# Order of the low-rank layer's chunks, and where the operands of the second attention are made

**Profile.** The page is one execution under the profiler, slowest core; times in us unless marked ns, Lnnn a source line. Parts: engine busy times, 40 slices in busy tenths (PEclk is TensorE's granted clock), DMA queues, the critical chain, the costliest instruction groups (busy, mean ns, idle before and its releaser), DMA issues. The chain is left out here.

```text
span 1044.4 us, 18136 instructions
## 1 busy us (share of the span) xinstructions
PE 926.0 (89%) x6702; PEld 465.0 (45%) x6702; DVE 703.4 (67%) x1537; ACT 585.1 (56%) x1118; POOL 229.1 (22%) x515
## 2 busy tenths in 40 slices
PE   5237999999999999889999788995899999999898
PEld 3212333333327776556777444553333333333554
DVE  7978999998415655666474384446989999841542
ACT  2334777878746665223767423343368788884332
POOL 4551333222110012410010140113022222221100
PEclk9655999999979999999999899997599999998999
DMA  4151112100011000000000100005211110000000
GB/s 106 53 159 32 33 33 94 32 3 3 2 35 77 1 1 1 2 1 1 1 2 1 47 11 20 1 1 173 69 34 32 33 33 2 3 2 1 1 21 20
DMA packets 23871, 30.68 MB, mean 29 GB/s; under 512 B 5840, under 2 KB 16464, under 8 KB 23504
## 3 DMA queue, kind: packets, MB, share of 16 engines
q1 hardware_dynamic: 23784, 29.54, 9.6%
HBM read 21.79 MB, written 7.34 MB: 28 GB/s over the span
## 5 line engine op out<-in xcount | busy, mean ns | idle before, releaser
L1389 DVE TENSOR_REDUCE negmax<-side_ps 128x2 f32<-128x1024 f32 (+3 forms) x256 | 286.0, 1169 | 26.9 <-PE side_ps L1277 26.1
L1462 ACT ACTIVATE probs<-score_ps 128x512 f32<-128x512 f32 (+2 forms) x360 | 177.3, 566 | 49.5 <-PE score_ps L1312 47.9
L1462 ACT ACTIVATE probs_lent<-score_ps 128x512 f32<-128x512 f32 (+2 forms) x280 | 140.4, 573 | 61.5 <-PE score_ps L1312 60.7
L1312 PE MATMUL score_ps<-q_stack,k_stack 54*128 54x512 bf16 (+3 forms) x768 | 168.1, 350 | 5.7 <-ACT probs_lent L1462 2.0
L1277 PE MATMUL side_ps<-k_stack,q_stack 54*128 54x512 bf16 (+3 forms) x768 | 136.3, 364 | 7.3 <-DVE negmax L1389 6.5
L1973 DVE SCALAR_TENSOR_TENSOR x<-banks,share,x 128x128 f32<-128x128 f32 x256 | 71.9, 345 | 75.0 <-PE banks L1924 74.1
L1924 PEld LDWEIGHTS banks<-w_moe,square 128*128 128x128 f32 x768 | 100.4, 191 | 46.5 <-issue 41.3
L1924 PE MATMUL banks<-w_moe,square 128*128 128x128 f32 x768 | 101.6, 275 | 0.8 <-DVE x L1973 0.4
L1909 PE MATMUL banks<-xT_first,w_moe 128*128 128x512 f32 x192 | 99.7, 605 | 0.0
L1312 PEld LDWEIGHTS score_ps<-q_stack,k_stack 54*128 54x128 bf16 x768 | 54.2, 96 | 94.3 <-ACT probs L1462 38.7
L1335 PE MATMUL sums_ps<-probs,v_tok 128*9 128x512 f32 (+3 forms) x848 | 91.7, 513 | 1.0 <-ACT sums L1452 0.8
(11 more groups left out here) (279 smaller groups left out, 1371.4 us busy)
## 6 DMA issues: line engine op xcount, KB each, us to landing
parts_rot<-probs_lent SPq DMA_DIRECT2D x4, 768.0 KB, 3.7
q_stack<-rows SPq DMA_DIRECT2D x192, 2.0 KB
parts_ali<-probs_lent SPq DMA_DIRECT2D x4, 768.0 KB, 3.9
w_pair<-w_pair SPq DMA_DIRECT2D x1, 2561.0 KB, 8.7
w_moe<-w_moe SPq DMA_DIRECT2D x1, 1540.0 KB, 6.7
q_stack<-parts_rot SPq DMA_DIRECT2D x16, 96.0 KB
k_stack<-parts_rot SPq DMA_DIRECT2D x16, 96.0 KB
q_stack<-parts_ali SPq DMA_DIRECT2D x16, 96.0 KB
```

The lines of the kernel that those rows point to most:

```text
L1312: last = pe.matmul(score_slot(m)[:, at:at + b - a], k_stack[own(s), first + kt * P:first + (kt + 1) * P], q_stack[own(s), first + a:first ...
L1389: last = dve.tensor_reduce(negmax[:, :, pair, first:first + step * (len(segments) - 1) + 1:step], bank[:, :, 0:len(segments) * n_keys * P] ...
L1462: act.activation(probs_of(g, i)[:, j, 0:w], score_slot(m)[:, 0:w], ACT.Exp).then_inc(exp_done.sem, 1)
```

**Timings so far.**

| what | value |
|---|---|
| time, three runs | 1052.87 us median (1047.44 to 1053.01) |
| the profiled execution | 1046.96 us, its span 1044.4 us |
| busy over the span | TensorE 89%, VectorE 67%, ScalarE 56%, GpSimd 22% |
| 605 to 620 us (recurrence, first norms) | TensorE 11.44 of 15.00 us busy |
| first products of the layer (logits) | start at 620.67 us, after VectorE's four additions and norms from 609.59 us on |
| 640 to 660 us (steps of the layer) | TensorE 20.00 of 20.00 us busy, granted clock 1.00 |
| 705 to 715 us (operands) | TensorE 5.07 of 10.00 us busy, granted clock 0.83 |
| 735 to 745 us (head of the attention) | TensorE 7.76, VectorE 8.87 of 10.00 us busy, granted clock 0.50 |
| first row of maxima sent to the stacks | 735.66 us; first score 741.5 us; first exponential 742.58 us |
| 755 to 775 us (attention) | TensorE 19.61 of 20.00 us busy, granted clock 0.82 |

**Task.**

```python
def layernorm(x): ...                       # mean and variance over the 128 features
x = x + _L1_attn_a_ref(layernorm(x), ...)   # linear recurrence over the batch axis
x = x + _L1_ffn_ref(layernorm(x), ...)      # low-rank layer: router, top 2 of 8, relu(wi x + B(A x)), wo
x = x + _L1_attn_b_ref(layernorm(x), w_attn, w_proj)
x = x + _L1_ffn_ref(layernorm(x), ...)

def _L1_attn_b_ref(x, w_attn, w_proj):      # 16 heads of 8 features, per batch, causal
    q, k, v = jnp.split(x @ w_attn.T, 3, axis=-1)
    ...
    att = jnp.einsum('bhqd,bhkd->bhqk', q, k) * (1.0 / math.sqrt(D))
    att = jax.nn.softmax(att + bias[None], axis=-1)
    y = jnp.einsum('bhqk,bhkd->bhqd', att, v)
    return y.transpose(0, 2, 1, 3).reshape(B, T, C) @ w_proj.T
```

**Change tried.** The layer takes chunks in the order 0, 1, 2, 3. Each chunk's norm for the attention comes two steps earlier than before (turned at the second step of the next chunk instead of the fourth). q, k and v of chunk 0 are made after steps 6, 7 and 8 of the layer, those of chunk 1 after steps 10, 11 and 12, in the transposition bank; ScalarE writes an fp32 copy beside the high part, and VectorE takes the rest from that copy. Stores of both and the load of group 0 follow within the stage. Chunk 2 and chunk 3 are made in the attention's head: TensorE takes products of chunk 2 ahead of the third item of its list, transposes the norm of chunk 3 ahead of the sixth, and takes the products of chunk 3 ahead of the eighth; GpSimd takes the root and the rests, VectorE scales chunk 3 after three side items. Three slots of the probabilities' ring are lent instead of two.

```diff
@@ -1342,8 +1347,8 @@
 
             pe.wait_ge(fixed.sem, fixed.at(16 * stacks.fixed))
             for n, item in enumerate(PE_ORDER):
-                if n == TAIL_TURN:
-                    tail.turn(pe, score_ps)
+                if n in tail.PE_AT:
+                    tail.step_pe(pe, tail.PE_AT.index(n), score_ps)
...
@@ -1425,7 +1430,9 @@
                                              ALU.mult)
                 return last
 
-            for item in SIDE_ORDER:
+            for n, item in enumerate(SIDE_ORDER):
+                if n == tail.DVE_AT:
+                    tail.scale(dve)
                 side(item)
...
@@ -1534,6 +1541,8 @@
                     early.root(pool)
                 else:
                     split_batch(item[1])
+                    if item[1] == 0:
+                        tail.lows(pool)
                     if early and early.bo is not None and 0 <= item[1] - BIAS_FROM < CHUNKS:
                         early.add_bias(pool, item[1] - BIAS_FROM)
...
 PAIRED = CHUNK // BATCH
 HALF_CW = CW // BATCH
...
 class PlainOperands:
 
...
+    SLOTS = 3
+    USES = "qkv"
 
...
         self.stacks, self.v_tok = stacks, v_tok
-        self.turned = core.counted("op_qk_turned", CHUNKS)
-        self.vps_ready = core.counted("op_v_product_ready", CHUNKS)
-        self.v_ready = core.counted("op_v_ready", CHUNKS)
+        self.vps_ready = core.counted("op_v_product_ready", CHUNKS // BATCH)
+        self.turned = core.counted("op_qk_turned", CHUNKS // BATCH)
+        self.v_ready = core.counted("op_v_ready", CHUNKS // BATCH)
...
+        self.normed = flat[:, 10 * CW:11 * CW].rearrange("p (j d) -> p j d", j=CHUNK)
+
+    def part(self, c, i, n):
+        return self.parts[:, c % 2, n if i == 0 else 2 * PARTS - 1 - n, :]
+
+    def rows(self, pe, c, i, bank):
+        return pe.matmul(bank, field(self.weights, W_ALI, self.USES[i]), self.xT[:, c * CW:(c + 1) * CW], start=True,
+                         stop=True)
+
+    def values(self, pe, c, bank):
         for j in range(CHUNK):
             t = CHUNK * c + j
-            last = pe.matmul(self.v_bank(c)[:, j * P:(j + 1) * P], self.xT[:, t * P:(t + 1) * P],
-                             field(self.weights, W_ALI, "v"), start=True, stop=True)
-        last.then_inc(self.vps_ready.sem, 1)
+            last = pe.matmul(bank[:, j * P:(j + 1) * P], self.xT[:, t * P:(t + 1) * P], field(self.weights, W_ALI, "v"),
+                             start=True, stop=True)
+        return last
+
+    def use_pe(self, pe, c, i):
+        self.shared.wait_empty(pe, (self.USES[i], c))
+        bank = self.shared.turn_ps[:, :]
+        last = self.rows(pe, c, i, bank) if i < 2 else self.values(pe, c, bank)
+        last.then_inc(self.shared.turn_filled.sem, 1)
+
+    def use_act(self, act, c, i):
+        self.shared.wait_filled(act, (self.USES[i], c))
+        bank = self.shared.turn_ps[:, :]
+        if i < 2:
+            self.wait_low(act, c, i)
+            act.mul(self.full[:, i, :], bank, self.scale if i == 0 else 1.0).then_inc(self.high_ready.sem, 1)
+            act.mul(self.part(c, i, 0), bank, self.scale if i == 0 else 1.0).then_inc(self.shared.turn_copied.sem, 1)
+            return
+        if c == 0:
+            act.wait_ge(self.ones_set.sem, self.ones_set.at(1))
+        act.copy(self.v_of(c), bank.rearrange("p (j g d) -> p j g d", j=CHUNK, d=DH)
+                 ).then_inc(self.shared.turn_copied.sem, 1)
+
+    def wait_low(self, act, c, i):
+        if c >= 1:
+            act.wait_ge(self.low_ready.sem, self.low_ready.at(2 * (c - 1) + i + 1))
+
+    def v_of(self, c):
+        b, t0 = divmod(CHUNK * c, SEQ_TILES)
+        return self.v_tok[:, b * HEADS:(b + 1) * HEADS, t0:t0 + CHUNK, 0:DH].rearrange("p h j d -> p j h d")
 
     def set_ones(self, pool):
         pool.memset(self.v_tok[:, :, :, DH:DH + 1], 1.0).then_inc(self.ones_set.sem, 1)
 
-    def rest_of(self, dve, c):
-        for i in range(2):
-            dve.wait_ge(self.high_ready.sem, self.high_ready.at(2 * c + i + 1))
-            if c >= 1:
...
+    def rest_dve(self, dve, c, i):
+        dve.wait_ge(self.shared.turn_copied.sem, self.shared.copied_at[self.USES[i], c])
+        if c >= 1:
+            dve.wait_ge(self.low_ready.sem, self.low_ready.at(2 * (c - 1) + i + 1))
+        dve.tensor_tensor(self.rest[:, i, :], self.full[:, i, :], self.part(c, i, 0),
+                          ALU.subtract).then_inc(self.rest_ready.sem, 1)
+
+    def middle(self, act, c, i):
+        act.wait_ge(self.rest_ready.sem, self.rest_ready.at(2 * c + i + 1))
+        act.copy(self.part(c, i, 1), self.rest[:, i, :]).then_inc(self.middle_ready.sem, 1)
 
     def low_of(self, pool, c):
         for i in range(2):
             pool.wait_ge(self.middle_ready.sem, self.middle_ready.at(2 * c + i + 1))
-            pool.tensor_tensor(self.parts[:, c % 2, self.place(i, 2), :], self.rest[:, i, :],
-                               self.parts[:, c % 2, self.place(i, 1), :], ALU.subtract).then_inc(self.low_ready.sem, 1)
+            pool.tensor_tensor(self.part(c, i, 2), self.rest[:, i, :], self.part(c, i, 1),
+                               ALU.subtract).then_inc(self.low_ready.sem, 1)
+
...
+    def load_first(self, sp):
+        for s in self.stored:
+            sp.wait_ge(s.sem, s.at(16))
+        load_stacks(self.core, sp, 0, self.stacks)
 
     def store(self, sp, c):
-        if c == CHUNKS // BATCH:
-            for s in self.stored:
-                sp.wait_ge(s.sem, s.at(16))
-            load_stacks(self.core, sp, 0, self.stacks)
-        if c != self.LAST:
-            self.store_parts(sp, c)
-
-    def store_parts(self, sp, c):
-        sp.wait_ge(self.high_ready.sem, self.high_ready.at(2 * c + 2))
         sp.wait_ge(self.low_ready.sem, self.low_ready.at(2 * c + 2))
         sp.dma_start(self.stacks.parts[:, :, c * CW:(c + 1) * CW].rearrange("a p n -> p a n"),
                      self.parts[:, c % 2, :, :]).then_inc(self.stored[c % 2].sem, 16)
...
+    PE_AT, DVE_AT = (2, 5, 7), 3
+    FIRST, LAST = CHUNKS // BATCH, CHUNKS - 1
+
+    def __init__(self, operands, norm):
+        core = operands.core
+        self.operands, self.norm, self.core = operands, norm, core
+        self.rooted = core.counted("tail_rooted", 1)
+        self.step = core.counted("tail_root_step", 5)
+        self.normed_ready = core.counted("tail_normed_ready", 1)
+        self.turned = core.counted("tail_normed_turned", 1)
+        self.xT_ready = core.counted("tail_xT_ready", 1)
+        self.normed = operands.normed
+
+    def step_pe(self, pe, step, banks):
+        op = self.operands
+        if step == 1:
+            pe.wait_ge(self.normed_ready.sem, self.normed_ready.at(1))
+            pe.wait_ge(op.high_ready.sem, op.high_ready.at(2 * self.FIRST + 1))
+            for j in range(CHUNK):
+                last = pe.transpose(banks[:, 0, j * P:(j + 1) * P], self.normed[:, j, :], self.core.ident)
+            last.then_inc(self.turned.sem, 1)
+            return
+        c = self.FIRST if step == 0 else self.LAST
+        if step == 2:
+            pe.wait_ge(self.xT_ready.sem, self.xT_ready.at(1))
+            pe.wait_ge(op.v_ready.sem, op.v_ready.at(1))
+        for i in range(2):
+            last = op.rows(pe, c, i, banks[:, i, :])
+        last.then_inc(op.turned.sem, 1)
+        op.values(pe, c, banks[:, 2, :]).then_inc(op.vps_ready.sem, 1)
 
     def wait_read(self, pe):
-        pass
+        op = self.operands
+        pe.wait_ge(op.v_ready.sem, op.v_ready.at(2))
+
+    def scale(self, dve):
+        norm, c = self.norm, self.LAST
...
+        dve.wait_ge(self.rooted.sem, self.rooted.at(1))
+        for j, t in enumerate(norm.tiles[c]):
+            last = dve.tensor_scalar(self.normed[:, j, :], self.core.x[:, t, :], norm.moments[:, c, j, 0:1],
+                                     norm.rstd[:, c, j:j + 1], ALU.subtract, ALU.mult)
+        last.then_inc(self.normed_ready.sem, 1)
+
+    def chunk_act(self, act, c, banks):
+        op, n = self.operands, c - self.FIRST
+        act.wait_ge(op.turned.sem, op.turned.at(n + 1))
+        act.wait_ge(op.stored[c % 2].sem, op.stored[c % 2].at(16))
+        for i in range(2):
+            scale = op.scale if i == 0 else 1.0
+            if n:
+                act.wait_ge(op.rest_ready.sem, op.rest_ready.at(2 * c))
+            act.mul(op.full[:, i, :], banks[:, i, :], scale)
+            act.mul(op.part(c, i, 0), banks[:, i, :], scale).then_inc(op.high_ready.sem, 1)
+        act.wait_ge(op.vps_ready.sem, op.vps_ready.at(n + 1))
+        act.copy(op.v_of(c), banks[:, 2, :].rearrange("p (j g d) -> p j g d", j=CHUNK, d=DH)
+                 ).then_inc(op.v_ready.sem, 1)
 
     def copies(self, act, banks):
-        self.operands.middles(act, CHUNKS - 1)
+        op = self.operands
+        self.chunk_act(act, self.FIRST, banks)
+        for i in range(2):
+            op.middle(act, self.FIRST, i)
+        act.wait_ge(self.turned.sem, self.turned.at(1))
```

(127 more changed lines are left out.)

26 lines of the change are left out of this document (12 added, 14 removed).

**Estimate beforehand.** TensorE was taken to bound the layer's steps, then a chain of small operations the attention's start. An attention 5 to 6 us earlier, mostly given back in the head, led to 1051.5 us, range 1043 to 1060 us; no full sum is given.

**Outcome.** Change in run time: +1.0%.

The kernel after takes 1059.00 us (median of 10 executions, 1057.36 to 1063.92), beside 1051.28 us for the kernel before on the same chip (10 executions, 1038.28 to 1053.67). The ratio is 1.0103, 95% interval 1.0073 to 1.0134: slower by about 10.8 us (7.7 us by the medians). A second comparison on another chip gave 1.0112 (1.0053 to 1.0172).

What follows compares the result with a forecast made beforehand.

Steps and rivals of the forecast that it cites:

- the wait between the layer's last products and the attention's first could shrink: Between layer and attention: the change takes batch 1's work out of the 21 us from 699.62 to 720.99 us.
- its chain: From the end of chunk 1's low parts to the attention's first side product: 10.3 us, as in the kernel before.
- the attention would start 5 to 6 us earlier: At the attention's first side product: it comes at about 715 to 716 us, for 720.99 us before.
- The low parts of chunk 1: Ahead of the attention: they end at about 707 us at the latest, 705 us if they slip in sooner.
- 5.2 us of products in the loop: In the layer's full loop: q, k and v of two chunks, overlapped about 2.6 us each, lengthen it by about 5.2 us.
- 3.3 us of later logits: At the layer's start: chunk 1 in second place makes the first logits wait for the recurrence's second half, estimated 3.3 us.
- the head gives back 3 to 9 us: In the attention's head: TensorE's insertions between side items starve VectorE, losing 3 us at full clock, 9 us at half.
- The scaling: In the attention's head: the transposes and a scaling were put at 1.1 us together.
- the first exponential would come between 3 us earlier and 4 us later: After the attention's head: its time against the kernel before, with TensorE nearly full from there on.
- The store of chunk 3: Ahead of the maxima's rows in the queue: its low parts end 18 to 21 us after the start, about when rows are due.
- the strongest way to be slower: In the attention's head: it starves at half clock and the late store holds the rows; the kernel ends near 1059 us.

**Why the prediction missed.**

The main cause of the measured outcome is the work on batch 1 in the attention's head. In the kernel after it takes 31.2 us from the first side product to the first score, for 20.6 us before (31.0 and 20.8 us in second profiles). With that work left out it takes 20.9 us, and the kernel as a whole takes 1048.38 us, ratio 0.9976 (0.9945 to 1.0006) to the kernel before, for 1059.00 us and 1.0103 with it. The timeline of the kernel after shows where the 10.6 us lie; "x" counts instructions, the bracket is the idle time ahead and what ended it. First one row of the kernel before, in which seven reductions follow each other without a wait:

```profile
721.51 8.01 DVE L1389 TENSOR_REDUCE negmax<-side_ps 128x2 f32<-128x1024 f32 x7
```

The kernel after:

```profile
725.38 2.36 DVE L1394 TENSOR_REDUCE negmax<-side_ps 128x2 f32<-128x1024 f32 x2 [1.59 <-PE side_ps L1282]
...
725.70 3.78 PE L2975 MATMUL score_ps<-xT,ali 128*128 128x512 f32 x4
...
729.27 1.82 PE L2981 MATMUL score_ps<-ali,xT 128*128 128x128 f32 x8
...
731.45 1.23 DVE L1394 TENSOR_REDUCE negmax<-side_ps 128x2 f32<-128x1024 f32 x1 [3.72 <-PE side_ps L1282]
...
732.59 2.91 DVE L3085 TENSOR_SCALAR probs_lent<-x,moments,rstd 128x128 f32<-128x128 f32 x4
...
735.19 14.45 SPq L3039 DMA_DIRECT2D parts_ali<-probs_lent  x2
...
738.52 3.25 PE L2975 MATMUL score_ps<-xT,ali 128*128 128x512 f32 x4
...
743.20 2.49 DVE L1401 TENSOR_REDUCE negmax<-side_ps 128x2 f32<-128x256 f32 x4 [3.17 <-PE side_ps L1282]
...
746.97 2.26 POOL L3029 TENSOR_TENSOR probs_lent<-probs_lent 128x512 bf16<-128x512 f32 x2
...
749.20 0.21 DVE L1384 COPY rows<-side_ps 48x128 bf16<-48x128 bf16 x1
...
749.68 4.88 SPq L1561 DMA_DIRECT2D q_stack<-rows  x6
...
755.76 0.30 PE L1315 MATMUL score_ps<-masks 64*128 64x128 bf16 x2 [0.16 <-DMA q_stack<-rows]
```

VectorE's reductions set the pace of the head. TensorE's products of chunk 2 leave it idle for 3.72 us, those of chunk 3 for 3.17 us, and scaling chunk 3 takes 2.91 us of its own time: 9.8 of the 10.6 us. How the loss divides among the three is read from this trace alone. The rows of maxima then go out at 749.68 us, 14.0 us later than before, and the first score follows them.

Point by point:

- **That the wait between the layer's last products and the attention's first could shrink** was right, and so was its chain: from the end of chunk 1's low parts to the first side product 10.3 us were forecast and 10.4 us came. This hand-over fell from 21.4 to 6.8 us.
- **That the attention would start 5 to 6 us earlier** was the first step that failed. The low parts of chunk 1 were to end at 705 to 707 us and ended at 714.14 us. (With the 10.3 us of the chain even the forecast's own figures give 715 to 717 us, that is 3 to 6 us earlier.) The forecast lengthened the way ahead by 8.5 us: 5.2 us of products in the loop and 3.3 us of later logits.

  From the stage's start to the layer's last products it took 19.1 us more (107.5 and 126.6 us; 16.8 us more in the second profile). Of the 19.1 us, 2.6 are the later logits. Products account for 6.3 us and waits for 2.7 us, as read where the granted clock stayed at 1.00 in the steps: with chunk 2's products moved ahead of the first side item the steps took 75.1 us for 66.1. The other 7.5 us go with the clock, 3.0 us between the logits and the first choice and 4.5 us in the steps (79.6 for 75.1): it was 0.69 up to the first choice and 0.94 in the steps, for 0.89 and 1.00 before, and the logits' products took 3.55 us for 2.01.

  So two terms were left out, the clock and the waits. Of the waits 2.2 us are TensorE's for the norm, which now comes two steps earlier: 1.10 us behind a scaling of four tiles that took 1.11 us, and 0.78 and 0.34 us behind two that took 2.78 us while GpSimd made low parts.

  In the profiles the attention started 3.6 us later (2.0 to 4.5 us counted from the stage's start). But the profiled executions of the kernel before had a mean granted clock of 0.922 and 0.926, where 12 of 20 had 0.920 or less, and those of the kernel after 0.907 and 0.915, where most had 0.918 or 0.919. By the timed runs all that the change does beside the work on batch 1 in the head gains 2.5 us (between 5.8 us gained and 0.6 us lost). So the gain is most likely well under the forecast, and its exact size stays open. That batch 0's place in the loop still brings a little is suggested by taking its operands back behind the loop: ratio 1.0122 for 1.0103.
- **That the head gives back 3 to 9 us** had the right mechanism, starved side items at half clock, and too small a size. This is the term that decides the outcome: the forecast of no change needs some 6 us here, and it was 10.6 us, above even the 9 us put for half clock. The scaling took 2.91 us where I had put 1.1; the two waits for TensorE's products came to 6.9 us.
- **That the first exponential would come between 3 us earlier and 4 us later** failed with these two: it came at 756.68 us for 742.58, 14.1 us later in the profiles.
- **The store of chunk 3**, which stands ahead of the rows in the queue, was forecast to be ready about when the rows are due, and that was right: GpSimd's last low parts were done at 746.97 + 2.26 = 749.23 us, 24.7 us after the start of the attention (18 to 21 forecast), and the queue issued the last store up to 735.19 + 14.45 = 749.64 us. The rows were copied by 749.41 us and sent at 749.68, so the store held them by 0.3 us at most.
- **The chances.** The forecast was 1051.5 us, with 0.42 on a change within 0.5% and 0.26 on slower by more; the kernel came out 1.0% slower. How 1051.5 us follows from a first exponential between 3 us earlier and 4 us later the working doesn't say: the middle of that is 0.5 us later, and 1051.5 us lay 1.4 us below the 1052.87 us then known. I had called half-clock starvation with rows held by the late store the strongest way to be slower, near 1059 us. The starvation came and the held rows did not; that 1059.00 us was measured is partly luck.

The prediction also did not ask what the move of batch 1 takes off the path. Behind the loop its products ran while the parts, stores and loads of batch 0 were under way. With batch 1 moved to the head and batch 0 left behind the loop, the hand-over shrank by 1.1 us and the head grew by 10.3 us, beside the kernel with only the order changed; in ratios 1.0122 for 1.0029.

**What to carry to other kernels.**

Work that runs in the shadow of a chain of transfers can cost next to nothing, however busy it looks; taken from there and put between the items of a pipeline whose pace another engine sets, it can cost far more, here 10.3 us in the head for 1.1 us off the hand-over. Moving a stage forward into a loop whose TensorE is full shortens the wait behind it and lengthens the loop: both must be summed to the same mark, the first product of the next stage. Counting from a mark ahead of the change leaves out what wandered before it, but not the clock behind it: two profiles with different clocks can turn a small gain into a loss, so the timed runs have to be asked too.

**What the runs showed of the hardware.**

The granted clock fell to 0.50 (1.2 GHz) after a wait at the layer's start in the new order. The 10 us from 620 us on, first in the kernel before, then in the kernel after:

```profile
620.00:630.00 10.00, 8.56 (x28) 4.63 (x28) 8.56 (x43) 2.65 (x4) 4.05 (x12) 0.83 0.26 46
...
620.00:630.00 10.00, 8.69 (x25) 5.98 (x26) 5.35 (x24) 2.12 (x3) 3.47 (x11) 0.50 0.25 48
```

The products of TensorE there, of the kernel after:

```profile
617.90 0.87 PE L1736 MATMUL turn_ps<-const,normed 128*128 128x128 f32 x4 [1.76 <-DVE normed L1725]
...
620.54 1.12 PE L1736 MATMUL turn_ps<-const,normed 128*128 128x128 f32 x4 [1.77 <-DVE normed L1725]
...
622.42 3.55 PE L2503 MATMUL small_ps<-w_lora,xT_lora 128*128 128x8 f32 x16 [0.77 <-ACT xT_lora L1750]
```

The granted clock was 1.00 up to 618.0 us and 0.50 from 618.3 us on: it fell behind the first wait (1.76 us), during the transposes that took 0.87 us, and the second wait (1.77 us) came after the fall. The same transposes took 0.63 and 0.66 us before. The Trainium skill, page "TensorE: Matmul & The Clock Gate", section "HAM oscillation — how this bites in real kernels", tells of a kernel whose TensorE waits for a transfer after each burst of products and starts the next burst at half clock. The trace agrees in that the clock fell right behind a wait, here one of 1.76 us for VectorE's norm.

The clock also fell without a wait. Of the kernel after, two stretches in the layer's steps:

```profile
645.00:650.00 5.00, 5.00 (x28) 3.48 (x27) 1.36 (x3) 1.37 (x2) 0.00 (x0) 0.89 0.00 0
650.00:655.00 5.00, 5.00 (x13) 2.93 (x13) 1.06 (x4) 1.37 (x2) 0.00 (x0) 0.50 0.00 0
```

TensorE was busy for all of both, and was granted 0.50 throughout the second. The kernel before has 1.00 in both. So a full engine is no proof that the clock stays; why it fell here no run shows.

VectorE's scaling of tiles in SBUF (on-chip memory) slowed beside GpSimd's two-input operations: four tiles took 2.78 us at 711.96 us, while GpSimd worked from 711.87 to 714.14 us, and 1.11 us where GpSimd was idle; in the head 2.91 us. Of the kernel after, alone:

```profile
674.19 1.11 DVE L1725 TENSOR_SCALAR normed<-x,moments,rstd 128x128 f32<-128x128 f32 x4
```

The Trainium skill, page "SBUF — State Buffer", section "Who interferes with whom", says that `tensor_scalar` can enter a mode that takes the port pair shared with GpSimd, and that whichever comes second blocks until the other is done. The trace agrees: at 711.96 us GpSimd had begun 0.09 us earlier, and VectorE's four tiles came out 1.67 us late. From 615 to 720 us one tile's scaling takes 0.34 us in the median and 1.19 us at the longest, about as long as one of GpSimd's two operations (2.27 us for both). In the head the scaling ran from 732.59 us beside these:

```profile
732.90 2.26 POOL L3029 TENSOR_TENSOR probs_lent<-probs_lent 128x512 bf16<-128x512 f32 x2
```
